# A Fourier layer: a new order of casts, subtractions and inverse in the pixel pass, the group mean in SBUF, and other stores and copies at the turn

## The edit

At the turn, the copies of the last image's modes are split between ScalarE and VectorE and put in another order, and the mixing waits for them slot range by slot range. The scratch has another layout, so that a store covers all 128 partitions: five stores in place of 32. The fetch of modes is written for this layout, and half of image 0's fetch is issued from ScalarE's queue. In the second pass the inverse over h of a slice, its casts and its subtractions move from ahead of a tile to between its two groups (the inverse at the first tile of an image and the casts and subtractions of the first two tiles excepted), the mixing of channels is issued ahead of the wait for a new slice's rows, the first subtractions of the next image stand in the gaps of the chain, and the group mean is copied to SBUF, from where the shift reads it. Left out of the diff below are the declarations of two semaphores and the new argument at two calls of `fetch_modes`.

```diff
@@
 PIECE = 16
 PIECES = C // PIECE
 QUARTER = 4
-STORE_SLOTS = 8
+KEEP_TO = (8, 16, 24, 28, 32)
 
 TILES = HH * W // TILE
 GRP = 1024
@@
         stats = sb("stats", [P, TILES * 4, 6])
         small = sb("small", [P, 12])
         mean_var, dev, spread = small[:, 0:2], small[:, 2:3], small[:, 3:4]
-        var_eps, rstd, scale, shift, minus_shift = (small[:, i:i + 1] for i in range(4, 9))
-
-        scratch = nc.dram_tensor("mixed_modes", [RI * B, SLOTS, JJ, HC * MY], F32).ap()
+        var_eps, rstd, scale, shift, minus_shift, centre = (small[:, i:i + 1] for i in range(4, 10))
+
+        scratch = nc.dram_tensor("mixed_modes", [QUAD, RI * B, SLOTS, C * QUARTER], F32).ap()
 
         ps_main = psum("ps_main", [P, 4, BANK])
         ps_slice = psum("ps_slice", [P, 2, BANK])
...
@@
             engine.dma_start(weights[i][:, o].rearrange("p o k -> p (o k)"),
                              (w1, w2)[i].rearrange("p o x y -> p o (x y)")[:, o].rearrange("p o k -> p (o k)")
                              ).then_inc(w_in[i], 16)
+
+        def fetch_modes(engine, b, firsts=(0, 1)):
+
+            src = scratch.rearrange("q (r b) k (j n) -> r b k j q n", r=2, j=JJ)
+            for first in firsts:
+                for jj in range(JJ):
+                    for r in range(2):
+                        part = src[(r + first) % 2, bass.ds(b, 1), :, jj].rearrange("a k q n -> (a k) q n")
+                        at = jj * C + r * SLOTS
+                        engine.dma_start(raw_in_order[at:at + SLOTS, first].rearrange("p (q n) -> p q n", q=QUAD),
+                                         part).then_inc(raw_in, 16)
+
+        def kept_views(b, g, sign):
+
+            q = g * 64 + sign * QD
+            src = cols[q:q + QD, sign:sign + MX, :].rearrange("p k (r y) -> p k r y", r=RI)
+            dst = [spec[half * C + g * SET:half * C + (g + 1) * SET, sign * MX:(sign + 1) * MX]
+                   .rearrange("p k y (r b) -> p k r y b", r=RI)[:, :, :, :, bass.ds(b, 1)]
+                   .rearrange("p k r y a -> p k r (y a)") for half in range(2)]
+            return src, dst
 
         def quarter(slot, q):
 
@@
             sp.wait_ge(a_modes, B)
             load_weights(sp, 1, 2)
 
-            def keep_mixed(first):
-
-                slots = slice(first, first + STORE_SLOTS)
-                sp.wait_ge(m_even, 2 * slots.stop)
-                sp.wait_ge(m_odd, 2 * slots.stop)
-                for q in range(QUAD):
-                    n = QUARTER * HC
-                    for jj in range(JJ):
-                        sp.dma_start(scratch[:, slots, jj, q * n:(q + 1) * n],
-                                     mixed[q * MODE:(q + 1) * MODE, slots, jj * n:(jj + 1) * n]).then_inc(m_out, 16)
-
-            for first in range(0, SLOTS, STORE_SLOTS):
-                keep_mixed(first)
-                if first + STORE_SLOTS == MX:
+            def keep_mixed(first, end):
+
+                sp.wait_ge(m_even, 2 * end)
+                sp.wait_ge(m_odd, 2 * end)
+                sp.dma_start(scratch[:, :, first:end].rearrange("q m k n -> (q m) k n"),
+                             mixed[:, first:end]).then_inc(m_out, 16)
+
+            for first, end in zip((0, *KEEP_TO), KEEP_TO):
+                keep_mixed(first, end)
+                if end == MX:
                     for t in range(NX):
                         load(0, t)
 
-            def fetch_modes(b):
-
-                src = scratch.rearrange("(r b) k j n -> r b k j n", r=2)
-                for first in range(2):
-                    for jj in range(JJ):
-                        for r in range(2):
-                            part = src[(r + first) % 2, bass.ds(b, 1), :, jj].rearrange("a k n -> (a k) n")
-                            at = jj * C + r * SLOTS
-                            sp.dma_start(raw_in_order[at:at + SLOTS, first], part).then_inc(raw_in, 16)
-
-            sp.wait_ge(m_out, 16 * QUAD * JJ * SLOTS // STORE_SLOTS)
-            fetch_modes(0)
+            sp.wait_ge(m_out, 16 * len(KEEP_TO))
+            fetch_modes(sp, 0, (0,))
 
 
             def store(b, t):
...
@@
             sums_over_w(B - 1)
 
 
-            pe.wait_ge(a_kept, B * COPIES)
             for slot in range(SLOTS):
+                if slot % MX == 0:
+                    pe.wait_ge(a_kept, (B - 1) * COPIES + COPIES // 4 * (slot // MX + 1))
+                    pe.wait_ge(a_kept_last, COPIES // 4 * (slot // MX + 1))
                 i, xx = (0, slot) if slot < MX else (1, SLOTS - 1 - slot)
                 if xx == (0, MX - 1)[i]:
                     pe.wait_ge(w_in[i], 16 * PIECES)
@@
                 sl = g // (2 * SL_TILES)
                 b, r, uses = at_ring(image, g // 2)
                 if halves[0] == 0:
-                    if g % (2 * SL_TILES) == 0:
-                        pe.wait_ge(copied, 2 * JJ * (SL * b + sl + 1))
                     if g % 2 == 0:
                         pe.wait_ge(ring_in[r], 16 * (uses + 1))
                     if not at_start(GROUPS_B * b + g - 1):
                         pe.wait_ge(gelu, GROUPS_B * b + g - 1)
+                new_rows = g % (2 * SL_TILES) == 0
+
+                def mixed_channels(k):
+                    o = g % 2 * GRP + k * BANK
+                    pe.matmul(ps_main[:, 2 * (g % 2) + k, :], mix[:], ring[r][:, o:o + BANK], start=True, stop=True,
+                              skip_group_check=True)
+
+                if new_rows:
+                    for k in halves:
+                        mixed_channels(k)
+                    pe.wait_ge(copied, 2 * JJ * (SL * b + sl + 1))
                 for k in halves:
-                    o = g % 2 * GRP + k * BANK
                     bank = ps_main[:, 2 * (g % 2) + k, :]
-                    pe.matmul(bank, mix[:], ring[r][:, o:o + BANK], start=True, stop=True,
-                              skip_group_check=True)
+                    if not new_rows:
+                        mixed_channels(k)
                     for a in range(2):
                         row = (g * GRP + k * BANK) // W + a - sl * SL_ROWS
                         mm = pe.matmul(bank[:, a * W:(a + 1) * W], rows[sl % 2][:, row, :],
@@
                 b = at_ring(image, 0)[0]
                 for t in range(TILES):
                     nxt = t // SL_TILES + 1
-                    if t % SL_TILES == 0 and not (last and nxt == SL):
+                    new_slice = t % SL_TILES == 0 and not (last and nxt == SL)
+                    if new_slice and t == 0:
                         kh_inverse(b + nxt // SL, nxt % SL)
                     pixels(image, 2 * t)
+                    if new_slice and t > 0:
+                        kh_inverse(b + nxt // SL, nxt % SL)
                     if t == 0 and not first:
                         pixels(image, 1, (0,))
                         group_mean(b - 1)
@@
 
         @block.scalar
         def _(act):
-            def keep_cols(b):
+            def keep_cols(b, sets):
 
                 act.wait_ge(a_cols, (b + 1) * COLS)
-                for g in range(SETS):
-                    for sign in range(2):
-                        q = g * 64 + sign * QD
-                        src = cols[q:q + QD, sign:sign + MX, :].rearrange("p k (r y) -> p k r y", r=RI)
-                        for half in range(2):
-                            dst = spec[half * C + g * SET:half * C + (g + 1) * SET, sign * MX:(sign + 1) * MX]
-                            dst = dst.rearrange("p k y (r b) -> p k r y b", r=RI)[:, :, :, :, bass.ds(b, 1)]
-                            dst = dst.rearrange("p k r y a -> p k r (y a)")
-                            if half == 0:
-                                nc.scalar.copy(dst, src).then_inc(a_kept, 1)
-                            else:
-                                nc.scalar.mul(dst[:, :, 0], src[:, :, 1], -1.0).then_inc(a_kept, 1)
-                                nc.scalar.copy(dst[:, :, 1], src[:, :, 0]).then_inc(a_kept, 1)
+                for sign in range(2):
+                    for g in sets:
+                        src, dst = kept_views(b, g, sign)
+                        nc.scalar.copy(dst[0], src).then_inc(a_kept, 1)
+                        nc.scalar.mul(dst[1][:, :, 0], src[:, :, 1], -1.0).then_inc(a_kept, 1)
+                        nc.scalar.copy(dst[1][:, :, 1], src[:, :, 0]).then_inc(a_kept, 1)
 
             act.wait_ge(setup_mm, 2)
             nc.scalar.copy(params[:], ps_main[:, 1, 0:3]).then_inc(setup_done, 1)
@@
             act.wait_ge(setup_done, 5)
             for piece in range(PIECES):
                 with act.Fori((B - 1) * piece // PIECES, (B - 1) * (piece + 1) // PIECES) as b:
-                    keep_cols(b)
+                    keep_cols(b, range(SETS))
                 if piece == PIECES - 1:
                     act.wait_ge(a_sums, B * A_TILES // SLOTS_A * SLOTS_A)
                 load_weights(act, 0, piece)
@@
             load_weights(act, 1, 1)
             act.wait_ge(a_modes, B)
             load_weights(act, 1, 3)
```

(44 more changed lines are left out.)

## The computation

```python
# x (16, 64, 256, 256) float32; MX = MY = 16; GROUPS = 32; EPS = 1e-5
w1 = w1_re + 1j * w1_im
w2 = w2_re + 1j * w2_im
x_ft = jnp.fft.rfft2(x, axes=(-2, -1))
top = jnp.einsum('bixy,ioxy->boxy', x_ft[:, :, :MX, :MY], w1)
bot = jnp.einsum('bixy,ioxy->boxy', x_ft[:, :, H - MX:, :MY], w2)
out_ft = jnp.zeros((B, C, H, W // 2 + 1), dtype=x_ft.dtype)
out_ft = out_ft.at[:, :, :MX, :MY].set(top)
out_ft = out_ft.at[:, :, H - MX:, :MY].set(bot)
x_spec = jnp.fft.irfft2(out_ft, s=(H, W), axes=(-2, -1))
x_loc = jnp.einsum('oi,bixy->boxy', conv_w, x) + conv_b[None, :, None, None]
h = jax.nn.gelu(x_spec + x_loc + x, approximate=False)
g = h.reshape(B, GROUPS, C // GROUPS, H, W)
mu = g.mean(axis=(2, 3, 4), keepdims=True)
var = g.var(axis=(2, 3, 4), keepdims=True)
h = ((g - mu) / jnp.sqrt(var + EPS)).reshape(B, C, H, W)
return h * gn_w[None, :, None, None] + gn_b[None, :, None, None]
```

## The kernel as it stood

| What | Value |
|---|---|
| Time, median of 3 runs | 2250.73 us |
| The profiled execution, its own time / its span | 2252.57 / 2250.8 us |
| TensorE (PE) busy | 1919.0 us, 85% |
| VectorE (DVE) busy | 1564.4 us, 70% |
| ScalarE (ACT) busy | 1246.9 us, 55% |
| GpSimd (POOL) busy | 586.4 us, 26% |
| HBM read / written | 562.97 / 272.63 MB, 371 GB/s over the span |

### One profiled run, no edit

How to read it: one execution, slowest core, us unless ns; L and a number is a source line. 1 busy time by engine, 2 the same in 40 slices (tenths; PEclk the granted TensorE clock), 3 DMA queues, 4 the chain that set the end, 5 groups by cost and what they waited for, 6 DMA issues and landing times. The chain is left out here.

```text
span 2250.8 us, 31382 instructions
## 1 busy us (share of the span) xinstructions
PE 1919.0 (85%) x11844; PEld 1068.6 (47%) x11844; DVE 1564.4 (70%) x2196; ACT 1246.9 (55%) x1477; POOL 586.4 (26%) x306
## 2 busy tenths in 40 slices
PE   6877877787786499999999999999999998999991
PEld 2333433333333455555555555555555555555550
DVE  2433443343342568988988988989889889889883
ACT  0211131121113467778777877777787777777773
POOL 0000000000000044434434434444344334344420
PEclk9999999999997799999999999999999999999995
DMA  9999999999998752999999999999999999999897
GB/s 385 408 410 381 408 387 408 405 381 409 376 408 335 249 219 100 410 366 386 396 369 410 388 369 426 362 372 420 361 389 399 360 402 391 349 427 359 369 412 323
DMA packets 161121, 837.66 MB, mean 372 GB/s; under 512 B 15569, under 2 KB 24657, under 8 KB 94417
## 3 DMA queue, kind: packets, MB, share of 16 engines
q1 hardware_dynamic: 160112, 823.08, 91.7%
q10 hardware_dynamic: 864, 12.58, 1.3%
HBM read 562.97 MB, written 272.63 MB: 371 GB/s over the span
## 5 line engine op out<-in xcount | busy, mean ns | idle before, releaser
L553 PE MATMUL ps_main<-head,mix 128*128 128x512 f32 x1664 | 890.0, 617 | 40.5 <-DMA head<-in_x 17.6
L557 PE MATMUL ps_main<-idft_w,row_modes 128*128 128x256 f32 x2048 | 838.6, 492 | 0.0
L557 PEld LDWEIGHTS ps_main<-idft_w,row_modes 128*128 128x128 f32 x2048 | 396.4, 194 | 511.9 <-issue 511.9
L763 DVE BATCH_NORM_STATS2 stats<-head 128x6 f32<-128x512 f32 x832 | 521.0, 682 | 90.7 <-ACT head L663 88.5
L663 ACT ACTIVATE head<-ps_main,params 128x1024 f32<-128x1024 f32 x416 | 460.5, 1115 | 205.0 <-PE ps_main L557 202.4
L825 POOL CAST row_modes<-row_modes 32x2048 fp32r<-32x2048 f32 x128 | 243.1, 1899 | 1131.5 <-ACT row_modes L639 1115.0
L603 ACT COPY spec<-cols 32x512 f32 (+1 forms) x64 | 68.9, 1077 | 560.3 <-DVE cols L707 559.2
L739 DVE TENSOR_TENSOR row_modes<-ps_slice,row_modes 32x512 fp32r<-32x512 f32 x512 | 352.7, 689 | 27.0 <-ACT row_modes L639 9.4
L639 ACT CAST row_modes<-ps_slice 32x512 fp32r<-32x512 f32 x512 | 308.8, 603 | 101.8 <-PE ps_slice L524 92.5
L829 POOL CAST row_modes<-row_modes 32x2048 fp32r<-32x2048 f32 x128 | 286.6, 2239 | 249.4 <-DVE row_modes L739 240.0
L455 PE MATMUL ps_slice<-head,dft_h 64*64 64x512 f32 x2048 | 254.0, 624 | 82.7 <-DMA head<-in_x 60.7
(11 more groups left out here) (50 smaller groups left out, 874.8 us busy)
## 6 DMA issues: line engine op xcount, KB each, us to landing
head<-in_x SPq DMA_DIRECT2D x464, 1024.0 KB, 10.7
out<-head SPq DMA_DIRECT2D x208, 1024.0 KB, 12.3
tail<-in_x SPq DMA_DIRECT2D x48, 1024.0 KB, 12.2
out<-tail SPq DMA_DIRECT2D x48, 1024.0 KB, 12.3
head<-in_w ACTq DMA_DIRECT2D x6, 2048.0 KB, 11.3
modes<-mixed_modes SPq DMA_DIRECT2D x128, 64.0 KB, 6.0
head<-in_w SPq DMA_DIRECT2D x2, 2048.0 KB, 12.9
mixed_modes<-spec SPq DMA_DIRECT2D x32, 128.0 KB, 3.0
```

The source lines that it names most:

```text
L553: pe.matmul(bank, mix[:], ring[r][:, o:o + BANK], start=True, stop=True, skip_group_check=True)
L557: mm = pe.matmul(bank[:, a * W:(a + 1) * W], rows[sl % 2][:, row, :], idft_w[:], start=False, stop=True, skip_group_check=True)
L763: nc.vector.bn_stats(stats[:, 2 * g + k, :], ring[r][:, o:o + BANK]).then_inc(bn, 1)
```

## Timing with the edit

The kernel needs nearly the same time, 0.28% less.

The changed kernel takes 2244.88 us (median of 20 runs) beside 2251.46 us for the kernel before (20 runs): ratio 0.9972, 95% interval 0.9961 to 0.9983, about 6 us less. The profiled execution spans 2245.8 us against 2250.8.

The account below looks back on a forecast made before the run. The turn was taken as a serial path, and the pixel pass as bound by TensorE (377 of 400 us) with DMA at 0.96. 13 + 14 - 4 = 23 us gave 2228 us, between 2207 and 2244.

Parts of the forecast that it names:

- The turn: Serial path between the two passes over x: 4 to 5 us off the mixing's start, inverse about 9 us earlier; 13 us.
- The waits for subtractions: Pixel pass: TensorE's 23.9 us of waits, about one an image, should go; 14 us of it counted as gain.
- The DMA engines' slack of four per cent: Pixel pass: DMA engines at 0.96 have four per cent to give, so 14 us of the 24 us was counted.
- Filling the chain's gaps: Pixel pass: subtractions in the chain's gaps, with the moved inverse, should remove 24 us of waits; 14 us counted together.
- The fetch in short runs: Fetches now reading short runs were put at a cost of 0.3 us an image, 4 us in all.
- The rival: Pixel pass: TensorE waits 2 to 3 us more for casts in 15 images, fetches slow DMA; about 2262 us; slower 0.04.

## Looking back

### Why the prediction was wrong

2228 us was forecast, with a range of 2207 to 2244, and 2244.9 us measured. The direction was right; the size of the second pass was not.

**The main cause.** The new turn with its fetches brought 11 us, where 13 less 4 were forecast, and the new order of the second pass, which was to bring another 14, gave about half of the 11 back. With the turn alone the kernel took 2238.6 us, 11.0 us below the kernel before by the ratio; with the new order of the pass alone it took 2253.3 us, 5.4 us above it (interval 1.8 to 9.2). The pass gained nothing because each image waits at its fifth tile (tile 4) for a turnaround: the statistics of the image before are summed up, its first tiles are normalised and stored, and only then can x be loaded into the first one's slot. Tile 4 starts 22.7 us after the summing in the kernel before and 23.0 us in the changed one (means of 13 images). Before the change a late inverse over h stood in this time, and x landed at 21.7 us, a microsecond ahead of the tile. In the changed kernel x lands at 22.9 us and comes last: TensorE sits idle about 4 us there, and does the inverse behind the tile.

**The turn: nearly right in its sum, by luck in part.** I expected 4 to 5 us at the start of the mixing and 9 us behind its last copy, 13 in all. The mixing started 5.9 us sooner, after 4.23 us of idle time in place of 10.66, which is more than expected. Behind the last copy it took 14.6 us to the first inverse over h in place of 19.9, a gain of 5.3 us and not 9. The two misses partly cancel: the first inverse started 11.0 us sooner, and the first summing of statistics came 12.2 us sooner in the changed kernel's trace.

**The waits for subtractions: the step that failed.** TensorE's waits for subtractions, 23.9 us in 14 pieces, were to go, and 14 us of it were to be gained. They went, and were no gain: TensorE's waits for x rose in their place, to 58.4 us in 15 pieces (46.7 and 11.7) from 21.9 before (15.1 and 6.8). I had read the wait's releaser and its size, and not asked what else the next tile needed and when it would be there. With the inverse at tile 4 alone put back ahead of its tile, the kernel took 2231.6 us, 11 us less than the change by the ratios, although waits for subtractions came back with 33.4 us: the wait that I wanted gone was mostly hidden time. The DMA engines' slack of four per cent was the wrong doubt; what counted was when this one load was issued and which stores stood ahead of it, not the total of the transfers.

**Filling the chain's gaps: a cost.** The subtractions placed in the gaps of the chain were counted as a part of the gain. VectorE's waits in the chain did vanish, but the first normalisation starts 7.5 us after the summing instead of 7.3, and GpSimd's casts, released earlier, now run beside the second and third normalisation, which take about 2.9 us in place of 1.35; VectorE's normalisations of an image take 18.2 us in place of 13.5. The second store leaves 1.8 us later, and x lands 1.2 us later. With the subtractions put back behind the first two normalisations x landed at 21.8 us and the kernel took 2231.5 us, 11 us less than the change. That is 17 us below the kernel before, of which the turn alone makes 11; the rest, about 6 us, is what the new order is worth without this cost, and the intervals hardly set it apart from nothing. The Trainium skill, SBUF — State Buffer, "Who interferes with whom", says that a VectorE instruction in a two-port mode, which `tensor_scalar` can enter, and a GpSimd instruction share one pair of ports, and that the first to issue holds it for its whole instruction. The trace agrees in that both take longer side by side: a cast 3.00 us beside these normalisations and 1.89 without one.

**The mean in SBUF.** The shift's last step still takes 1.73 us on 128x1 elements beside a cast of 1.89 us, and took 1.94 us when it read the mean from PSUM; where no cast runs, at the end of the kernel before, it takes 0.23 us. I had counted no gain for this step, rightly. That the cast beside it is the reason is not shown by a run of its own.

**The fetch in short runs: no cost seen.** I counted 4 us, which no row gave. The packets take 0.6 to 0.7 us more of all DMA engines per image, but the kernel with the new turn and its fetches was 11.0 us faster by the ratio, about as much as its first summing was sooner (11.3). The interval of that ratio, 7.0 to 15.3 us, does not rule 4 us out.

**The rival.** I had named as the way to a loss that the inverse's old slot hid GpSimd's casts, for 2 to 3 us an image. The kind was right: the slot hid something. But it was the wait for x, and the loss of the pass alone is 5.4 us in 15 images, 0.4 us each. TensorE's waits for GpSimd's rows, 7.4 us before, were gone in the changed kernel.

**The proof of the path.** When the load of tile 4 was issued one store sooner in the changed kernel, the time fell to 2220.0 us, 26 us below the change by the ratios (to about 7 us). The same edit in the kernel before left it at 2253.2 us beside 2252.2: there the duplicated rows, ready at 22.6 us, came last and not x. So the new order of the pass is worth most once x comes sooner.

### What to carry to other kernels

A wait with a named releaser is worth its length only if nothing else would have ended at about the same moment (here x had landed only one microsecond before the rows were ready): ask for each input of the waiting instruction when it arrives, and try the second last as well as the last. Where buffers are in a ring, look for the place in a period where the load depends on the end of the period before, and put independent work there; work moved out of it is added. When work is pulled forward on one engine, check what it releases on another engine, and what that runs beside.

### What was not expected of the hardware

The granted clock of TensorE falls once in nearly every image, in the kernel before as well as after it: to its lower level, 1.2 GHz, mostly at 20 to 24 us after the summing and mostly for 6.8 us. TensorE has just stood idle there: 1.7 us ahead of tile 4's inverse in the kernel before, 3.9 us ahead of tile 4 in the changed one. From the first summing to the last, 95.6 us of the kernel before and 92.2 us of the changed one are at the lower level. With the load issued sooner, and two waits of 1.3 and 1.1 us in place of one of 3.9, it is 23.9 us. The length of the wait alone does not tell: the kernel before, with waits of 1.7 and 0.6 us, was granted 0.62 in its nine microseconds around tile 4, as the changed one was. At half rate, the 68 us less are worth 34 us of full-speed work if TensorE is busy in all of them, an upper estimate from these numbers; the measured gain of that run is 26 us. I had reckoned a wait by its length only; the slow work behind it has a price as well. The Trainium skill, TensorE: Matmul & The Clock Gate, "HAM oscillation — how this bites in real kernels", tells of a kernel whose clock falls at each wait for a transfer. The traces of the changed kernel agree, with 0.62 granted in the nine microseconds around tile 4 against 1.00 with the sooner load.
